# Spreading the W1 and W2 loads over the output tiles, moving Wo loads and value copies, and splitting routing steps in a transformer layer kernel

**Profile.** The page is one execution under the profiler, slowest core; times in us unless marked ns, Lnnn a source line. Parts: engine busy times, 40 slices in busy tenths (PEclk is TensorE's granted clock), DMA queues, the critical chain, the costliest instruction groups (busy, mean ns, idle before and its releaser), DMA issues.

```text
span 1327.6 us, 19602 instructions; the slowest of 8 cores (1299.0 to 1327.6 us)
## 1 busy us (share of the span) xinstructions
PE 1173.3 (88%) x6524; PEld 492.3 (37%) x6524; DVE 519.3 (39%) x856; ACT 595.7 (45%) x826; POOL 399.2 (30%) x471
## 2 busy tenths in 40 slices
PE   3687987889788889798887879889999999999998
PEld 2343332233233333333333324444444444444443
DVE  7672467444543444434433248710330131032013
ACT  4444776677665565555554556543013103201300
POOL 4274333200366545444446440240210010011000
PEclk9888998989999999999998889989999999999999
DMA  9964999940336655343426597997440141033012
GB/s 235 200 120 57 113 107 114 107 41 1 107 93 157 161 136 121 116 146 119 137 72 118 125 179 247 237 202 153 146 153 1 39 152 64 0 127 127 1 64 95
DMA packets 91894, 155.74 MB, mean 117 GB/s; under 512 B 25587, under 2 KB 54315, under 8 KB 91798
## 3 DMA queue, kind: packets, MB, share of 16 engines
q0 software_dynamic: 69488, 85.81, 37.8%
q1 hardware_dynamic: 21746, 68.31, 14.8%
q10 hardware_dynamic: 564, 0.37, 0.2%
HBM read 219.92 MB, written 58.21 MB: 209 GB/s over the span
## 4 chain that ended last, share of the span: by engine, by line
PE 67%; DMA 10%; DVE 8%; issue 7%; ACT 6%; POOL 1%; DVEq 0%; another core or an unknown queue 0%; ACTq 0%; SPq 0%; POOLq 0%
PE ps L1113 17%; PE ps L1129 17%; PE ps L945 8%; PE ps L889 6%; DMA we<-ewb_scr,widx 6%; PE ps L1040 4%; PE ps L1014 4%; PE ps L880 4%; PE ps L1044 3%; ACT p L1240 2%; DMA wqk<-Wq 2%; DMA xr<-x 1%; DVE qraw L1358 1%; PE psh L936 1%; DVE yt L1756 1%
## 5 line engine op out<-in xcount | busy, mean ns | idle before, releaser
L1240 ACT ACTIVATE p<-ps,negc 128x1024 bf16<-128x1024 f32 (+1 forms) x320 | 300.3, 980 | 212.6 <-PE ps L1014 197.2
L1129 PE MATMUL ps<-w2r,h 128*128 128x512 bf16 x1024 | 224.4, 379 | 0.0
L1113 PE MATMUL ps<-yn,w 128*128 128x512 bf16 x1024 | 224.0, 382 | 0.0
L1309 ACT ACTIVATE h<-ps 128x512 bf16<-128x512 f32 x128 | 76.4, 597 | 319.4 <-PE ps L1113 319.4
L778 POOL DMA_INDIRECT we<-ewb_scr,widx x156 | 159.2, 1021 | 198.7 <-PE ps L945 166.6
L945 PE MATMUL ps<-we,xT 128*128 128x512 bf16 x624 | 161.5, 388 | 40.6 <-DMA we<-ewb_scr,widx 22.6
L889 PE MATMUL ps<-xn,wqk 128*128 128x512 bf16 x512 | 133.5, 387 | 21.5 <-DVE qraw L1358 7.9
L1113 PEld LDWEIGHTS ps<-yn,w 128*128 128x128 bf16 x1024 | 100.8, 99 | 122.3 <-issue 3.0
L1129 PEld LDWEIGHTS ps<-w2r,h 128*128 128x128 bf16 x1024 | 98.9, 98 | 123.8 <-issue 6.8
L856 POOL DMA_INDIRECT g<-yx_scr,posu x16 | 23.6, 1477 | 368.7 <-DVE ob L1774 356.4
L1040 PE MATMUL ps<-p,v 128*64 128x512 bf16 (+3 forms) x640 | 118.7, 372 | 13.5 <-DVE p L1650 13.3
(11 more groups left out here) (221 smaller groups left out, 1145.3 us busy)
## 6 DMA issues: line engine op xcount, KB each, us to landing
yx_scr<-orow SPq DMA_DIRECT2D x39, 512.0 KB
ewb_scr<-ew POOLq DMA_DIRECT2D x64, 256.0 KB, 13.8
xt<-x SPq DMA_DIRECT2D x16, 512.0 KB, 12.5
w<-W POOLq DMA_DIRECT2D x32, 256.0 KB, 15.9
xr<-x SPq DMA_DIRECT2D x16, 512.0 KB, 6.8
xy_scr<-xo SPq DMA_DIRECT2D x16, 512.0 KB, 7.8
w2r<-W POOLq DMA_DIRECT2D x32, 256.0 KB, 24.2
ob<-xy_scr SPq DMA_DIRECT2D x16, 512.0 KB, 3.3
```

The lines of the kernel that those rows point to most:

```text
L1113: i = e.matmul(pb[j % 4], W1R[j // 8][:, o:o + 128], YN[b][:, k * 512:(k + 1) * 512], start=k == 0, stop=k == 7)
L1129: i = e.matmul(pb[4 + u % 2 * 2 + hf], H16[hk][:, o * 128:(o + 1) * 128], W2R[:, hk * D + hf * 512:hk * D + (hf + 1) * 512], start=q == 0, ...
L1240: e.activation(A(P[i % NPB], q0, [[1024, 128], [512, 2], [1, w]]), A(ps, i % 2 * 1024 + q0, [[4096, 128], [512, 2], [1, w]]), AF.Exp, bias ...
L1309: e.activation(H16[j][:, :], pb[j % 4], AF.Relu).then_inc(S["act_h"], 1)
```

**Starting point.**

| | before |
|---|---|
| time, median of 3 | 1323.08 us (1322.56 to 1326.66) |
| time of the profiled execution | 1329.19 us |
| its span, slowest core (3) | 1327.6 us |
| spans of the 8 cores | 1299.0 to 1327.6 us |
| mean granted TensorE clock, by core | 0.961 to 0.974 |
| TensorE matmul busy | 1173.3 us, 88% |
| ScalarE busy | 595.7 us, 45% |
| VectorE busy | 519.3 us, 39% |
| chain that ended last, TensorE | 67% |
| chain that ended last, DMA | 10% |
| chain that ended last, VectorE | 8% |

**Computes.**

```python
xn = _layernorm(x)                              # x: (8, 2048, 1024), fp32
# attention branch, 16 heads of 64, causal, relative bias
z = _rms_norm(xn, ln1_w)
q, k, v = z @ Wq, z @ Wk, z @ Wv                # q and k normalised by head
y = softmax(scale * (q @ k.T + bias) + mask) @ v
y = y @ Wo + xn
y = relu(_rms_norm(y, ln2_w) @ W1) @ W2 + y     # W1: 1024x4096, W2: 4096x1024
# expert branch, top 2 of 10 gates (8 true experts, 2 null)
p = softmax(xn @ gate_w.T + gate_b)
w2, sel = top_k(p, 2)                           # null experts masked, rest renormalised
f = sum_over_selected(w * (xn @ expert_w[e] + expert_b[e]))
out = x + y + f
```

**Change tried.**

- Load of x tiles 12 to 15 waits until all Wk and Wq pieces of the first two pairs have landed.
- Value copies of tiles 8 to 11 move from ScalarE to VectorE in the first stage.
- The routing chain is cut so that one instruction is issued at each route event, where there were up to five; the two 2048-wide comparisons are made in two halves each (two more instructions in all).
- The split of the expert bias (eight instructions, 16 x 1024) was one block at the fifth last pair of attention steps; it becomes one instruction at a time from the fourteenth last on.
- Wo pieces 0 to 3 are issued at expert groups 20 to 23, pieces 4 to 7 at 32 to 35, where all eight were at 32 to 35.
- W1's quarter 3 is issued one piece per output tile from tile 1 on, and W2's quarter 3 in pairs of pieces at tiles 9 to 12; before, all sixteen pieces followed tile 8 in one run.
- The transposed output tiles use four PSUM buffers, where there were two.

```diff
 def _on_act(u):
-    return u[0] in ("Z", "J") or (u[0] == "V" and u[1] < 12)
+    return u[0] in ("Z", "J") or (u[0] == "V" and u[1] < 8)
...
+            if tt == 4:
+                e.wait_ge(ld_qk[0], 256)
             if tt + 8 < NTT:
                 e.wait_ge(S["dve_xn"], tt + 1)
                 x_load(tt + 8)
...
+                if g == 20 and hf == 0:
+                    e.wait_ge(S["pe_f"], USE[("P", 47)] + 1)
+                if 20 <= g < 24 and hf == 0:
+                    wo_load(g - 20)
                 if g == 32 and hf == 0:
                     e.wait_ge(S["pe_f"], USE[("P", 63)] + 1)
-                if 32 <= g < 36:
-                    wo_load(2 * (g - 32) + hf)
+                if 32 <= g < 36 and hf == 1:
+                    wo_load(g - 28)
...
         for k in range(8):
             w1_load(2, k)
-        e.wait_ge(S["dve_xo"], 9)
         for k in range(8):
+            e.wait_ge(S["dve_xo"], k + 2)
             w1_load(3, k)
-        w2_load(3)
+        for k in range(8):
+            if k % 2 == 0:
+                e.wait_ge(S["dve_xo"], k // 2 + 10)
+            w2_piece(3, k)
...
         def yn_tr(t):
             on.wait_ge(S["dve_y16"], t + 1)
-            if t >= 2:
-                on.wait_ge(S["act_ev"], t - 1)
+            if t >= 4:
+                on.wait_ge(S["act_ev"], t - 3)
             for c in range(8):
-                o = (4 + t % 2) * 1024 + c * 128
+                o = (4 + t % 4) * 1024 + c * 128
...
+                elif u[0] == "V" and u[1] >= 8 and part == PARTS["V"] - 1:
+                    on.wait_ge(S["pe_f"], USE[u] + 1)
+                    C(Vt[0][:, u[1] * 512:(u[1] + 1) * 512], pb[fill_psum(u)]
+                      ).then_inc(S["f_dve"], 1)
...
             serial(TR(gi[:, :], A(cmp1, 0, [[512, 128], [16, 8], [1, 16]]), AX.X, ALU.add))
+            yield
...
-            elif n == NM - 5:
-                on.wait_ge(S["ld_eb"], 64)
-                for j, r in enumerate((0, 32)):
...
+            elif n == NM - 14:
+                routing = bias_split()
```

More of the change, by code:

```diff
@@ L378 @@
 RT_B = 34
-RT_END = 75
+RT_END = 77
 class Waits:
@@ L790, in wo_load, with w2_piece @@
                         ).then_inc(S["ld_wo"], 16)
+        def w2_piece(q, k):
+            hk = 8 * q + k
+            e.dma_start(W2R[:, hk * D:(hk + 1) * D], w_d["W2"][hk * 128:(hk + 1) * 128, :]
+                        ).then_inc(ld_w2[q], 16)
         def w2_load(q):
-            for hk in range(8 * q, 8 * q + 8):
-                e.dma_start(W2R[:, hk * D:(hk + 1) * D], w_d["W2"][hk * 128:(hk + 1) * 128, :]
-                            ).then_inc(ld_w2[q], 16)
+            for k in range(8):
+                w2_piece(q, k)
         e.wait_ge(S["dve_rt"], RT_END)
@@ L1026, in values @@
             if s == 0:
-                on.wait_ge(S["f_act"], FREE[("V", 11)])
+                on.wait_ge(S["f_act"], FREE[("V", 7)])
+                on.wait_ge(S["f_dve"], FREE[("V", 11)])
                 on.wait_ge(S["act_lg"], 4)
@@ L1216, in act_prog @@
                     continue
-                elif u[0] == "V":
+                elif u[0] == "V" and u[1] < 8:
                     tt = u[1]
@@ L1279, in y_ev @@
             e.copy(A(YN[t // 4], t % 4 * 128, [[4096, 128], [512, 8], [1, 128]]),
-                   A(psh, (4 + t % 2) * 1024, [[8192, 128], [128, 8], [1, 128]])
+                   A(psh, (4 + t % 4) * 1024, [[8192, 128], [128, 8], [1, 128]])
                    ).then_inc(S["act_ev"], 1)
@@ L1602, in route_d @@
                           ALU.add))
+                yield
+            serial(TT_(goff[:, :], goff[:, :], gi[:, :], ALU.subtract))
             yield
-            serial(TT_(goff[:, :], goff[:, :], gi[:, :], ALU.subtract))
             for p, gwp in ((0, gw2), (1, gw3)):
@@ L1607, in route_d @@
                 m16 = A(cmp1, 0, [[512, 128], [8, NTT], [1, 8]])
+                serial(TT_(m16, d3(gwp, 8), A(rk, 0, [[136, 128], [8, NTT], [1, 8]]), ALU.mult))
                 yield
-                serial(TT_(m16, d3(gwp, 8), A(rk, 0, [[136, 128], [8, NTT], [1, 8]]), ALU.mult))
                 serial(TR(rsel[:, o:o + NTT], m16, AX.X, ALU.add))
+                yield
                 serial(TT_(m16, d3(gwp, 8), A(goff, 0, [[8, 128], [0, NTT], [1, 8]]), ALU.mult))
@@ L1627, in route_d @@
             serial(C(posu[:, :], fpos[:, :]))
+            yield
             serial(STT(gsel[:, :], nul[:, :], 64.0, gsel[:, :], ALU.mult, ALU.add))
+            yield
             for p in range(2):
                 o = p * NTT
[L1631 to L1635, removed]
+                r3, g3 = [[128 * NTT, 128], [128, 8], [1, 128]], [[80 * NTT, 128], [80, NTT], [1, 40]]
+                for h in (0, 8):
+                    serial(TT_(A(Rh[p], 128 * h, r3), A(rsel, o + h, [[32, 128], [1, 8], [0, 128]]),
+                               A(iota_f, 0, [[128, 128], [0, 8], [1, 128]]), ALU.is_equal))
+                    yield
                 serial(TT_(A(Gh[p], 0, g3), A(gsel, o, [[32, 128], [1, NTT], [0, 40]]),
                            A(iog, 0, [[SLOTS, 128], [0, NTT], [1, 40]]), ALU.is_equal))
+                yield
                 serial(TS(A(Gh[p], 40, g3), A(Gh[p], 0, g3), iota_p[:, :], None, ALU.mult))
@@ L1643, in route_d, with bias_split @@
             assert rt[0] == RT_END, rt[0]
+        def bias_split():
+            on.wait_ge(S["ld_eb"], 64)
+            for j, r in enumerate((0, 32)):
+                p = slice(r, r + 16)
+                eb2 = cwT2[p, 1024:2048]
+                C(eb2, eb32[p, :]).then_inc(S["dve_eb"], 1)
+                yield
+                on.wait_ge(S["dve_eb"], 3 + 2 * j)
+                TT_(ebl[p, :], eb32[p, :], eb2, ALU.subtract).then_inc(S["dve_sb"], 1)
+                yield
+                on.wait_ge(S["dve_sb"], 1 + 2 * j)
+                TS(eb2, eb2, m8[p, 0:1], None, ALU.mult).then_inc(S["dve_sb"], 1)
+                yield
+                on.wait_ge(S["dve_sb"], 2 + 2 * j)
+                STT(eb2, ebl[p, :], m8[p, 1:2], eb2, ALU.mult, ALU.add
+                    ).then_inc(S["dve_eb"], 1)
+                yield
         def near_bias(i):
```

**Effect.** New time over old: 0.988, so faster.

The changed kernel took 1310.96 us in the median of 10 runs (1306.19 to 1368.26), beside 1327.29 us for the kernel before in the runs made with it. The ratio of the two is 0.988, with a 95% interval of 0.9856 to 0.9904: 16 us of 1323. The profiled execution took 1311.76 us, and its slowest core, 3 again, spans 1310.0 us.

What follows compares the result with a forecast made beforehand. The prediction took TensorE to bound the kernel, with only its waiting time to be regained. Its terms, 6 + 2 + 3 + 1 + 2 - 1 = 13 us, took 1323.1 us to 1310 us, range 1300 to 1321 us.

Steps and rivals of the forecast that it cites:

- The spread pieces give 6 us: End of the output tiles: an xr load meets one or two weight pieces, not sixteen; 6 us of TensorE's 9.5 us wait gained.
- strongest way to the other side: Pieces fill queues between tiles 1 and 12, or held x tiles stall the first stage: about 1327 us; chance of slower 0.07.
- the same bytes begin about 25 us earlier: Output tiles: the spread W1 and W2 pieces move the same weight bytes, started about 25 us earlier.
- The held x tiles give 2 us: First stage: x loads held back free the queues for Wq, for which TensorE waited 6.7 us; 2 us gained.
- 1 us charged for the value copies on VectorE: First stage: VectorE, already the busier engine there, takes over copies; 1 us lost.
- Routing 3 us, bias split 2 us: Attention: smaller routing steps gain 3 us of 9.1 us waits; near its end, the spread bias split some 2 of 3.0 us.
- Wo pieces 1 us: Attention with experts: half the Wo pieces leave the stretch where expert weights are waited for, 8.7 us; 1 us gained.
- The four PSUM buffers give nothing: Transposed output tiles: the four PSUM buffers give no gain of their own.
- W2 does not turn into a wait: After the output tiles: the same weight bytes begin about 25 us earlier, so W2 should not become a new wait.

**Why the forecast of the total was right and its largest term wrong.**

The forecast was 1310 us, and 1310.96 was measured. Its sum was 13 us of gain; the stages show 16.2. That the two agree so well is luck: the forecast gave 6 us to the spread pieces, whose stage lost 10.2, and 7 us to all other parts, whose stages gained 26.6. So each step is judged for itself.

- **The cause of the outcome.** The kernel is 1.2% faster since three of its stages gain more than a fourth, the output tiles, loses. Over the cores' medians the first stage shortened from 125.2 to 115.3 us, the attention up to the first expert product from 236.4 to 228.7, and the attention with experts from 412.0 to 403.0; the output tiles grew from 75.7 to 85.9 us. With the weight pieces put back in one run, and all else as changed, the output tiles took 74.1 us and the other stages stayed within 2.3 us; three kernels on the same chip that had the spread pieces took 83.5 to 86.3. So the spread pieces of W1 and W2 are the cause of the loss. The gains come in the main from the held x tiles (6 to 7 us), the smaller routing groups (4 to 6) and, less surely, the earlier Wo pieces (about 6).
- **"The spread pieces give 6 us" was wrong, in sign.** The step that failed was that a load of xr (an output tile's rows of x) would meet one or two pieces in place of sixteen and so be fast. The sixteen pieces in one run are issued late, from 832.5 to 841.0 us on core 3 of the kernel before, and only the last four of the sixteen loads meet them: that kernel has a single xr load of 17.59 us in its chain, and a median of 6.8. Spread from tile 1 on, a piece stands beside every load and every store, at about one of each per 3.9 us tile. All of them then land late: xr in a median of 17.6 us, the stores in 17.5, against 6.8 and 7.8. 17.6 us are four and a half tiles, and four xr and four xo buffers take turns, so from tile 6 on, where the step from tile to tile on core 3 grows from 3.5 to 4.2 us to between 3.7 and 6.9, it is set by transfers: ScalarE waits for xr (27.5 us in ten waits), VectorE for ScalarE or for a store, and TensorE for VectorE (17.3 us of waits against 9.5). The spreading alone, in the kernel before, made the output tiles 5.7 us longer and the kernel slower by 0.8% (ratio 1.0078, 1.0033 to 1.0123). The forecast had named this as its strongest way to the other side, but gave it little weight.
- **The bytes that the stage must move.** The forecast had the same bytes begin about 25 us earlier, and left 3.5 us of the 9.5 us wait for what they share with xr. But more of them now land inside the stage. In the median of the cores the DMA engines moved 18.7 MB in the output tiles before and 21.7 after, at 250 and 252 GB/s. With the pieces in one run, and all else as changed, it was 19.3 MB; with the spreading alone, in the kernel before, 20.9, against 19.0 in another kernel on its chip without it. So the spreading moved 2 to 3 MB into this stage that had landed in the feed-forward part. An estimate from these numbers, at 252 GB/s: the 3.0 MB between before and after take 11.9 us, and 10.2 were measured; the 2.4 MB between after and the pieces in one run 9.5 us, and 11.8 were measured; the 1.9 MB of the spreading alone 7.5 us, and 5.6 were measured. With the spread pieces the DMA engines are busy for a share of 0.98 of the stage on core 3, where it was 0.91.
- **The hint was in the profile before.** The sixteen late pieces held nobody up: with W2's pieces landing after a median of 24.2 us, TensorE's waits in the feed-forward part show none for them. A transfer that nobody waits for was moved to where each of its neighbours was waited for. From 792.7 to 830 us of the kernel before the DMA engines' share was 0.81 and TensorE never idle (37.30 of 37.30 us); in the kernel after, from 785 to 830 us, the share is 1.02, which is full, and TensorE busy for 37.32 of 45.00 us.
- **How the queues share.** The Trainium skill, DMA: Bandwidth & Descriptors, section Queues, rings and completion order, says that each DMA engine goes round the queue rows that have work, a packet at a time. By that rule the pieces on GpSimd's queue slow the transfers of sync's queue for as long as there are pieces. The traces agree: with the pieces in one run xr took 6.7 us and the W1 pieces 19.4 in the median, spread out 17.6 and 12.0.
- **"The held x tiles give 2 us" was right in mechanism and mis-sized.** Holding back the last four x tiles took away TensorE's wait of 6.7 us for Wq, and the whole first stage shortened by 9.9 us. The changed kernel without this hold took 123.6 us for the stage, against 117.4 to 117.6 in three kernels with it on the same chip; the hold alone in the kernel before gave 118.4, against 125.4 on its chip, and a ratio of 0.9948 (0.9908 to 0.9989). The term was 6 to 7 us, about all of the visible wait, which the forecast had discounted to 2. The 1 us charged for the value copies on VectorE was not seen: with the copies and without the hold the stage took 123.6 us, with neither 125.2, on different chips.
- **"Routing 3 us, bias split 2 us."** Right in mechanism. With the larger routing groups and the bias block back in the changed kernel, the wait for p stood at 9.2 us instead of 4.4 on the slowest core, and the stage to the first expert product took 234.6 us, against 229.0 to 230.8 in three kernels beside it: 4 to 6 us where 3 were forecast. The bias split took 2 us from TensorE's wait near the end of the attention (3.0 us on every core before, 0.8 to 1.2 after), but no gain shows in its stage: 404.6 us with the block back, 403.8 and 404.5 in two kernels beside it without.
- **"Wo pieces 1 us."** Right in sign, and probably too small. With all eight Wo pieces issued late again, the stage with experts took 410.0 us where three kernels beside it took 403.8 to 404.6, so about 6 us, from one profile of each; equal code differed by 2.6 us between two profiles on another chip.
- **"The four PSUM buffers give nothing."** They were not tried alone. With them, and the pieces in one run, the output tiles took 74.1 us, 1.6 less than before, which is within the difference between chips.
- **"W2 does not turn into a wait."** Right: the feed-forward part and the combination took 458.1 to 458.8 us in the medians of every kernel run.
- **What stays open.** The spread cost 11.8 us inside the changed kernel and 5.7 us inside the one before, with 21.7 and 20.9 MB moved in the stage. A likely reason, argued and not shown, is the eleven W1 pieces issued at the end of the attention: on core 3 they began 19.4 us ahead of the first Wo product before (773.3 and 792.7 us) and 14.7 us ahead after (749.8 and 764.5), so that more of them were still under way when the spread pieces joined. Of the 26.6 us that the other stages gained, the hold of the x tiles, the routing groups and the Wo pieces account for 16 to 19 when undone one by one; the rest was not traced to a part, and a stage with the same code differs by up to 5.6 us between chips.

**What to carry to other kernels.**

Before spreading a burst of transfers, ask who waits for the burst and who waits for what it passes. A late burst that lands before its first use costs only the few transfers beside it; the same bytes beside every load of a short ring of buffers cost each of them, and once the DMA engines are full the ring no longer covers it. Count also the bytes that a stage must move in its time: where its DMA engines are nearly always busy, bytes brought forward into it lengthen it. Holding back transfers that are needed late, so that those needed first have the queues, is the same rule turned to gain. And when several small changes go in together, read the time by stage: a right total can hold a term that is wrong by 16 us.

**What the runs showed of the hardware beyond what was expected.**

- The transfers on sync's queue slow down together when GpSimd's pieces run beside them, although the total rate hardly changes. In the output tile stage of core 3 the DMA engines moved 18.63 MB in 75.7 us before and 21.85 MB in 86.6 us after, 246 and 252 GB/s; the median xr load over the run went from 6.8 to 17.6 us, and the median store from 7.8 to 17.5. Over all eight cores and all eight kernels the stage's rate was 244 to 274 GB/s.
- TensorE's granted clock fell after idle time, and not at once. From 830 to 851.1 us of the kernel after, with TensorE busy 11.40 of 21.10 us, the granted clock was 0.78 in the mean of the stretch, between the full level of 2.4 GHz and the lower of 1.2. In the kernel before, the clock stayed at 1.00 from 850 to 865 us, with TensorE busy 8.73 of 15.00 us, and only then fell: 0.71 from 865 to 868.4 us and 0.50, the lower level, from 868.4 to 873. The whole stage held 66.17 us of busy time before and 68.92 after for the same work. So 2.7 us of core 3's 10.9 are longer matmul time, which the lower mean clock of the stage (0.91 against 0.95) can account for, and 8.2 are idle time.
- The stage with experts took 412.0 us in the median of the cores on one chip, and 417.6 and 415.0 in two profiles on another, for the same code in that stage. In the profile with 417.6 the granted clock of cores 4 to 7 was 0.951 to 0.958. A change of that size in it wants comparison on one chip.
